# Self attention, cross attention and experts by row tile: the second tile's attention interleaved with the first tile's chain, and no filler matmuls between the quads

### What does this kernel compute?

```python
# self attention: 16 heads of 8, causal
k, q, v = proj(W_key), proj(W_query), proj(W_value)
scores = einsum('bhqd,bhkd->bhqk', q, k) * hd ** (-0.5)
weight = softmax(where(causal, scores, -inf))
out = einsum('bhqk,bhkd->bhqd', weight, v)
out = einsum('bto,po->btp', out, W_proj) * W_proj.shape[-1] ** (-0.5)
...
# cross attention: 16 heads, 32 context rows
scores = where(mask == 0, -1e-09, einsum('bhqk,bhck->bhqc', Q, K) / sqrt(DK))
x = einsum(softmax(scores), V) @ wo.T + bo
...
# experts: a shared one and 8 gated ones (top 2), hidden width 512, silu
shared = silu(x @ shared_w1.T) @ shared_w2.T
gates = softmax over the top 2 of x @ gate_w.T, 0 elsewhere
out = shared + sum_e gates[e] * (silu(x @ experts_w1[e]) @ experts_w2[e].T)
```

### What was edited?

Everything from the projections of the second layer on is done by row tile. There are eight attention steps instead of four quads: the four quads of tile 0, then the four of tile 1. Keys, queries and values of the second half of the rows are projected between the steps of tile 0. While tile 1 goes through its quads, the chain of tile 0 (weighed values, projection, norm, cross attention) is written between its steps, on every engine; the chain of tile 1 is written between the expert units of tile 0. There are 18 expert units, 9 for each tile; a unit's four expanding matmuls have 128 columns instead of 256. All PSUM results of the chain share the ring of three banks with the scores. The transposed scores and the weighing become 24 matmuls for each quad instead of 16, with the same number of columns in sum. The `keep_warm` fillers of the chain go, and the warming count of the turned maxima is 0 everywhere. All diagonal blocks are masked on GpSimd, ScalarE takes one exponential of 768 columns for a step of tile 0 and two of 896 for a step of tile 1, and the gates' exponential becomes a power of e on GpSimd. ScalarE loads the table of Silu after the last attention exponential, and the tables of Exp and again Silu around the cross exponential of tile 1.

```diff
-    places = []
-    for g in range(QUADS):
-        for u in range(NU):
-            for i in range(GROUPS):
-                places.append(("s", g, u, i))
-                if g >= 1 and u == 0 and i == 1:
-                    places.append(("m", g - 1, 0, 0))
-    places.append(("m", QUADS - 1, 0, 0))
+
+    steps = [(g, u) for u in range(NU) for g in range(QUADS)]
+    between = {
+        0: [[], [], [], [("K", 0)]],
+        1: [[], [], [], [("Q", 0)]],
+        2: [[], [], [], [("K", 1)]],
+        3: [[], [], [], [("Q", 1), ("V", 0)]],
+        4: [[], [], [], [("pvT", 0)]],
+        5: [[("attT", 0)], [("x4", 0)], [], [("x4T", 0)]],
+        6: [[("cs", 0)], [], [], [("pT", 0)]],
+    }
+    places = [("s", 0, 0, i) for i in range(GROUPS)]
+    for n in range(STEPS - 1):
+        more, (g, u) = between[n], steps[n + 1]
+        places += [("s", g, u, 0), *more[0], ("s", g, u, 1), ("m", *steps[n]), *more[1],
+                   ("s", g, u, 2), *more[2], ("s", g, u, 3), *more[3]]
+    places += [("m", QUADS - 1, 1), ("co", 0), ("coT", 0), ("x5", 0), ("pvT", 1), ("x5T", 0), ("attT", 1), ("gate", 0)]
+    places += [(kind, 1) for kind in ("x4", "x4T", "cs", "pT", "co", "coT", "x5", "x5T", "gate")]
     return places
 
...
-            live = live_as(live_bits.bitcast(I32))
-            for g in range(POOL_QUADS):
-                for i, diagonal in enumerate(diagonals(g)):
-                    pool.wait_ge(exp_done, 4 * g + i + 1)
-                    bits = diagonal.bitcast(I32)
-                    pool.tensor_tensor(bits, bits, live[i], ALU.mult).then_inc(live_pool, 1)
-            for k in (4, 5, 6):
-                for u in range(NU):
-                    rstd_of(k, u, slice(u, u + 1))
...
+            def mask_diagonals(n):
+                pairs_ = (slice(0, GROUPS),) if n < QUADS else (slice(0, 2), slice(2, 4))
+                for k, heads in enumerate(pairs_):
+                    pool.wait_ge(exp_done, exps_by(n) - len(pairs_) + k + 1)
+                    bits = diagonals(n, heads).bitcast(I32)
+                    pool.tensor_tensor(bits, bits, live[:, None, None].broadcast_to([P, heads.stop - heads.start, 2, OWN]),
+                                       ALU.mult).then_inc(live_pool, 1)
...
+            for n in range(5):
+                mask_diagonals(n)
+            rstd_of(4, 0, slice(0, 1))
+            for n in range(5, STEPS):
+                mask_diagonals(n)
+            rstd_of(5, 0, slice(0, 1))
+            pool.wait_ge(euler_set, 1)
+            gate_powers(0)
+            rstd_of(4, 1, slice(1, 2))
+            rstd_of(5, 1, slice(1, 2))
+            gate_powers(1)
+            rstd_of(6, 0, slice(0, 1))
+            rstd_of(6, 1, slice(1, 2))
...
+            def exponents(n):
+                if n >= 2:
+                    act.wait_ge(pv_done, n - 1)
+                act.wait_ge(st_ps, n + 1)
+                if n < QUADS:
+                    do(prob[:, n % 2, :, 0:FIRST], banks[:, 4:8, 0:FIRST], ACT.Exp, scale=SCORE_SCALE).then_inc(exp_done, 1)
+                else:
+                    for pair in range(2):
+                        do(prob[:, n % 2, 2 * pair:2 * pair + 2], banks[:, 4 + 2 * pair:6 + 2 * pair, 0:LATER], ACT.Exp,
                            scale=SCORE_SCALE).then_inc(exp_done, 1)
-                    else:
...
+            exponents(0)
+            copy_keys(0)
+            exponents(1)
+            copy_queries(0)
+            exponents(2)
+            copy_keys(1)
+            exponents(3)
+            copy_queries(1)
+            spread_values(source("V", 0)[:, 0:Q], 1).then_inc(copied, 1)
+            copy_weighed(0)
+            exponents(4)
+            copy_turned("attT", 0, attT)
+            act.wait_ge(drained, drained_by("x4", 0))
+            do(x4raw[:], source("x4", 0)[:, 0:P], ACT.Copy).then_inc(copied, 1)
+            exponents(5)
+            copy_turned("x4T", 0, x4T)
+            cross_exponents(0)
+            exponents(6)
+            copy_cross_weights(0)
+            exponents(7)
+            copy_turned("coT", 0, catt)
...
+            copy_weighed(1)
+            copy_turned("x5T", 0, x5T)
+            hidden(0)
+            copy_turned("attT", 1, attT)
+            hidden(1)
+            hidden(2)
+            copy_turned("x4T", 1, x4T)
+            hidden(3)
+            hidden(4)
+            act.preload_act_table(ACT.Exp)
+            cross_exponents(1)
+            act.preload_act_table(ACT.Silu)
+            copy_cross_weights(1)
+            hidden(5)
+            hidden(6)
+            hidden(7)
+            copy_turned("coT", 1, catt)
+            hidden(8)
+            copy_turned("x5T", 1, x5T)
+            for x in range(9, UNITS):
+                hidden(x)
...
+            for n in range(4):
+                g, u = (n + 1) % QUADS, (n + 1) // QUADS
+                row_maxima(g, u, 0)
+                row_maxima(g, u, 1)
+                with_maxima(n, 0)
+                row_maxima(g, u, 2)
+                row_maxima(g, u, 3)
+            row_maxima(1, 1, 0)
+            row_maxima(1, 1, 1)
+            with_maxima(0, 1)
+            row_maxima(1, 1, 2)
+            row_maxima(1, 1, 3)
+            share_of_sums(0)
+            row_maxima(2, 1, 0)
+            row_maxima(2, 1, 1)
+            with_maxima(1, 1)
+            V.bn_stats(stats[:, 3, 0], source("x4", 0)[:, 0:P]).then_inc(drained, 1)
+            dve.wait_ge(drained, drained_by("x4", 0))
+            chain(V.bn_aggr(mv[:, 3, 0], stats[:, 3, 0]))
+            V.tensor_scalar(var[:, 3, 0:1], mv[:, 3, 0:1, 1], EPS * D * D, None, ALU.add).then_inc(var_ready[3], 1)
+            row_maxima(2, 1, 2)
+            dve.wait_ge(copied, copied_by("x4", 0))
+            norm_apply(4, 0, (0,), lambda t: x4raw[:], x4)
+            row_maxima(2, 1, 3)
+            row_maxima(3, 1, 0)
+            cross_scores(0)
+            row_maxima(3, 1, 1)
+            with_maxima(2, 1)
+            cross_maxima(0)
+            row_maxima(3, 1, 2)
+            row_maxima(3, 1, 3)
+            with_maxima(3, 1)
+            cross_sums(0)
+            cross_scaled(0)
...
+            norm_stats(5, (0,), held("x5", 0))
+            norm_apply(5, 0, (0,), held("x5", 0), x5, drained)
+            share_of_sums(1)
+            gate_logits(0)
+            norm_stats(4, (1,), held("x4", 1), EPS * D * D)
+            gate_ranks(0)
+            norm_apply(4, 1, (1,), held("x4", 1), x4, drained)
+            add_expert(0)
+            gate_shares(0)
+            add_expert(1)
+            cross_scores(1)
+            add_expert(2)
+            cross_maxima(1)
+            add_expert(3)
+            cross_sums(1)
+            add_expert(4)
+            cross_scaled(1)
+            add_expert(5)
+            norm_stats(5, (1,), held("x5", 1))
+            add_expert(6)
+            norm_apply(5, 1, (1,), held("x5", 1), x5, drained)
+            add_expert(7)
+            add_expert(8)
+            gate_logits(1)
+            dve.wait_ge(e_added, SLICES)
...
+            norm_stats(6, (0,), lambda t: total[:, t])
+            gate_ranks(1)
+            norm_apply(6, 0, (0,), lambda t: total[:, t], x6)
+            gate_shares(1)
+            for x in range(SLICES, UNITS):
+                add_expert(x)
+            dve.wait_ge(e_added, UNITS)
+            norm_stats(6, (1,), lambda t: total[:, t])
+            norm_apply(6, 1, (1,), lambda t: total[:, t], x6)
...
-            pe.wait_ge(mq_sb, 2)
-            for half in range(2):
+            def take(*place):
+                p = PLACES.index(place)
+                if p >= 3:
+                    old = PLACES[p - 3]
+                    if is_drained(old):
+                        pe.wait_ge(drained, drained_by(*old))
+                    if is_copied(old):
+                        pe.wait_ge(copied, copied_by(*old))
+                return place_bank(p)
...
+            def maxima(g, u, warming):
+                dst = take("m", g, u)
+                for _ in range(warming):
+                    mmul(dst, warm[:, 0:P], warm[:], start=True, stop=True)
+                pe.wait_ge(drained, drained_by("s", g, u, GROUPS - 1))
+                turn(dst[:, 0:P], smax[:, g, u], ident[:]).then_inc(filled, 1)
+
+            def turned(n):
+                g, u = n % QUADS, n // QUADS
+                pe.wait_ge(drained, drained_by("m", g, u))
+                if n >= 1:
+                    pe.wait_ge(exp_done, exps_by(n - 1))
...
+                for t in range(2 * u + 2):
+                    first = max(u * P, t * OWN)
+                    for i in range(GROUPS):
+                        last = mmul(bank[4 + i][:, t * P:t * P + (u + 1) * P - first],
+                                    kT[group(i, GROUP), g // 2, t * P:(t + 1) * P],
+                                    q2[group(i, GROUP), g, first:(u + 1) * P], start=True, stop=True)
+                last.then_inc(st_ps, 1)
...
```

(230 more changed lines are left out.)

461 lines of the change are left out of this document (185 added, 276 removed).

### Where does the old version spend its time?

One profiled execution on the slowest core, in us unless ns is written; L12 is line 12 of the kernel. 1 busy time (PEld: TensorE's weight loads), 2 busy tenths in 40 slices (PEclk: granted clock), 3 DMA queues, 4 the chain that ended last, 5 costly groups with the idle time before them and its releaser, 6 DMA issues.

```text
span 163.6 us, 2976 instructions; the slowest of 8 cores (159.6 to 163.6 us)
## 1 busy us (share of the span) xinstructions
PE 140.1 (86%) x1149; PEld 91.7 (56%) x1149; DVE 83.5 (51%) x273; ACT 69.6 (43%) x131; POOL 37.3 (23%) x57
## 2 busy tenths in 40 slices
PE   0599989699968868989999996998878999999980
PEld 0236446687723424725555543554454899999970
DVE  0073366688696887237773743335964422121134
ACT  3058585223764837423425254311361485323310
POOL 8405048202730001850244251002002000000002
PEclk9999999999995999999999999999999999999998
DMA  4999999910000000000000000000000000000001
GB/s 116 233 308 318 336 348 317 352 69 4 2 0 0 0 0 0 4 0 0 2 2 4 0 4 0 4 0 0 0 0 0 0 4 2 0 0 4 0 0 32
DMA packets 2656, 10.08 MB, mean 62 GB/s; under 512 B 433, under 2 KB 1105, under 8 KB 2258
## 3 DMA queue, kind: packets, MB, share of 16 engines
q1 hardware_dynamic: 2498, 9.62, 18.6%
q10 hardware_dynamic: 144, 0.26, 0.6%
HBM read 9.75 MB, written 0.13 MB: 60 GB/s over the span
## 4 chain that ended last, share of the span: by engine, by line
PE 67%; DVE 15%; issue 6%; ACT 5%; DMA 3%; POOL 2%; POOLq 0%; DVEq 0%; ACTq 0%
PE bank L1372 10%; PE bank L1354 10%; PE bank L1191 7%; PE bank L952 4%; PE bank L1204 4%; PE bank L947 3%; DMA w_in<-in_w_in 3%; PE bank L1165 3%; PE bank L1237 3%; DVE stats L661 2%; PE bank L981 2%; DVE hid_mem L816 2%; DVE hmax L820 1%; ACT decay_mem L447 1%; PE bank L1329 1%
## 5 line engine op out<-in xcount | busy, mean ns | idle before, releaser
L391 POOL TENSOR_TENSOR rstd<-var,minus_half 128x2 f32<-128x2 f32 (+1 forms) x12 | 7.5, 624 | 86.6 <-DVE var L666 86.4
L849 DVE CUSTOM_DVE_ANT_0 level_mem<-bank,s_pack_sel 128x256 bf16<-128x256 f32 (+1 forms) x32 | 16.5, 555 | 13.7 <-PE bank L1191 13.6
L447 ACT ACTIVATE level_mem<-bank 128x512 f32<-128x512 f32 (+2 forms) x30 | 12.6, 435 | 22.0 <-PE bank L1354 16.9
L947 PE MATMUL bank<-warm 128*128 128x512 bf16 x78 | 20.4, 395 | 0.0
L1372 PEld LDWEIGHTS bank<-experts,level_mem 128*128 128x128 f32 x144 | 18.6, 191 | 1.0 <-ACT level_mem L447 0.2
L1372 PE MATMUL bank<-experts,level_mem 128*128 128x128 f32 x144 | 18.9, 276 | 0.0
L1354 PE MATMUL bank<-x5T,experts 128*128 128x256 f32 x72 | 18.5, 382 | 0.0
L1191 PE MATMUL bank<-chan_mem 32*128 32x256 f32 (+1 forms) x64 | 16.3, 521 | 1.0 <-DVE smax L849 1.0
L930 DVE SCALAR_TENSOR_TENSOR hq_mem<-bank,gates,hq_mem 128x128 f32<-128x128 f32 x16 | 5.6, 350 | 18.7 <-PE bank L1372 18.7
L447 ACT ACTIVATE decay_mem<-bank 128x896 f32<-128x896 f32 (+1 forms) x12 | 9.3, 809 | 12.1 <-PE bank L1204 10.1
L1354 PEld LDWEIGHTS bank<-x5T,experts 128*128 128x128 f32 x72 | 12.4, 191 | 1.5 <-ACT x5T L447 0.5
(11 more groups left out here) (244 smaller groups left out, 251.5 us busy)
## 6 DMA issues: line engine op xcount, KB each, us to landing
experts<-in_w SPq DMA_DIRECT2D x3, 1536.0 KB, 21.6
s_pack_ffn<-in_pack_ffn SPq DMA_DIRECT2D x1, 768.0 KB, 10.9
s_pack_cross<-in_pack_cross SPq DMA_DIRECT2D x1, 748.0 KB, 13.1
s_pack_lev<-in_pack_lev SPq DMA_DIRECT2D x1, 576.0 KB, 8.6
s_pack_mem<-in_pack_mem SPq DMA_DIRECT2D x1, 560.0 KB, 12.0
s_pack_att<-in_pack_att SPq DMA_DIRECT2D x1, 512.5 KB, 14.2
s_pack_out<-in_pack_out SPq DMA_DIRECT2D x1, 448.0 KB, 9.6
s_pack_bc<-in_pack_bc SPq DMA_DIRECT2D x1, 320.0 KB, 6.7
```

Of the source, the lines that this page charges most:

```text
L391: pool.tensor_tensor(rstd[:, k - 1, tt], var[:, k - 1, tt], minus_half[:, tt], ALU.pow).then_inc(rstd_ready[k - 1], 1)
L447: return nc.scalar.activation(out_, in_, func, **kw)
L849: V.tensor_tensor_reduce(out=masked_scores[:, p % 4, 0:keys], in0=place_bank(p)[:, 0:keys], in1=tri_q[:, T - keys:], scale=1.0, scalar=NEG ...
L947: mmul(bank[free][:], warm[:, 0:P], warm[:], start=True, stop=True)
```

### How long did it take before?

| | |
|---|---|
| time, median of 3 runs | 165.64 us (164.66 to 165.94) |
| the profiled execution | 165.39 us; span of its slowest core 163.6 us, of all cores 159.6 to 163.6 us |
| TensorE matmul busy | 140.1 us (86%) |
| VectorE busy | 83.5 us (51%) |
| ScalarE busy | 69.6 us (43%) |
| GpSimd busy | 37.3 us (23%) |
| chain that ended last | PE 67%, DVE 15%, issue 6%, ACT 5%, DMA 3%, POOL 2% |

### What was expected?

TensorE was taken to bound the kernel from 70 us on; at most 17.5 us to save, less 1.5 us of extra matmuls and 9 us of waits, gave 7 us saved: 158.6 us, range 153.5 to 164.5 us.

### Faster or slower?

The edit cost 13.2% of the run time.

The changed kernel takes 187.92 us (median of 4 runs, 186.23 to 189.29) against 165.23 us for the kernel before: 1.132 times the time, 95% interval 1.120 to 1.145. The forecast was 158.6 us, faster; the kernel is slower by 22.7 us. The profiled execution, the longest of the four, took 189.29 us; its slowest core, core 5, has a span of 187.5 us.

The account below looks back on a forecast made before the run.

Parts of the forecast that it names:

- The granted clock stays up: From 70 us on: the sum has no term for a falling clock; only the rival names one.
- its rival: Engines' orders interlock: eight steps 1.5 us more each, expert units 0.3; clock falls in a gap; about 169 us; slower 0.09.
- The fillers between the quads are time to be won (5.67 us): In the quads, 5.67 of TensorE's 33.58 busy us are fillers, not work; removing them makes room for the other tile's work.
- The real work stays as it is, plus 1.5 us: Quads, chain and experts: TensorE's real work 71.2 us, plus 1.5 us for more matmuls in turned scores and weighing.
- The waits cost 9 us: TensorE waits: 3 to 4 us beside VectorE, 3 us before tile 0's experts, 2 to 3 us in them; 9 us summed.
- An expert unit of 128 columns costs 0.89 us: Experts: four expanding matmuls of 128 columns cost 0.89 us, against 0.87 us for two of 256; experts stay near 32 us.

### Why was the prediction wrong?

The main cause of the slowdown is the clock of TensorE. In the changed kernel it fell to 1.2 GHz at about 70 us on the slowest core, whose span is 187.5 us, and came back at 138 to 139 us; in the 63.4 us from 70.6 to 134 us, all at that level, TensorE was busy for 62.29 us. At the full clock the same instruction order is no slower than before: with two fillers for each attention step, a core that kept the clock at 1.000 had a span of 158.7 us, one of the same run with a mean clock of 0.908 had 173.3 us, and the best core of the kernel before 159.6 us. The low clock added 32.2 us to TensorE's busy time (113.3 against 81.1 us in the table below).

The time from 66 us to the end can be taken apart from these windows: of core 0 of the kernel before, then of its fillers alone, then the same of core 0 with two fillers a step. The columns are the span, then busy time and records of PE, PEld, DVE, ACT and POOL (with the fillers those that have any), then the granted clock, the DMA share and GB/s.

```profile
66.00:122.50 56.50, 50.75 (x449) 27.39 (x444) 32.49 (x104) 20.03 (x36) 12.79 (x18) 1.00 0.00 1
122.50:159.60 37.10, 32.55 (x220) 30.28 (x220) 10.47 (x41) 13.43 (x21) 1.09 (x2) 0.98 0.02 5
...
66.00:122.50 56.50, 11.88 (x44) 3.53 (x44) 0.00 (x0) 1.00 0.00 1
...
66.00:114.70 48.70, 46.04 (x520) 26.23 (x523) 25.93 (x91) 17.74 (x35) 14.82 (x17) 1.00 0.01 2
114.70:158.70 44.00, 38.51 (x322) 36.46 (x322) 17.81 (x67) 15.28 (x26) 5.42 (x6) 1.00 0.01 4
...
66.00:114.70 48.70, 3.49 (x10) 0.99 (x16) 1.00 0.01 2
```

In us (real work is TensorE's busy time less the fillers; the rest is its idle time, the end after the last expert unit with it):

| | real work | fillers | idle | sum |
|---|---|---|---|---|
| before, core 0 | 71.4 | 11.9 | 10.3 | 93.6 |
| two fillers a step, core 0, full clock | 81.1 | 3.5 | 8.1 | 92.7 |
| after, core 5 | 113.3 | 0 | 8.2 | 121.5 |

Six of the 16 filler records are missing in the second row, and 0.8 us of its idle time stands at them.

Point by point:

- *The granted clock stays up.* This is the step that failed, and it alone turns the sign. The sum of the prediction held the clock at its high level throughout and had no term for it. It counted the clock only in its rival, as something that a gap of TensorE would bring, and priced the whole of that rival at about 169 us. That price doesn't close either: eight steps at 1.5 us and 18 expert units at 0.3 us are 17.4 us, which in place of the 9 us of forecast waits gives 167.0 us and leaves 2 us for the clock, and on top of them gives 176.0 us. There was no gap on the slowest core: the clock fell inside a slice of 1 us in which TensorE's busy time was 1.00 us, after score and transposed-score matmuls of 32 rows. With four fillers of 32 rows for each step the clock fell as early, and the kernel took 199.4 us (one run); with the same number of fillers of 128 rows it held past 90 us on every core of the profiled run, and the kernel took 179.3 us. The section on HAM oscillation of the Trainium skill's page "TensorE: Matmul & The Clock Gate" puts the fall down to idle gaps of TensorE; here the measurement goes the other way, with 62.29 of 63.40 us busy at the low clock.
- *The fillers between the quads are time to be won (5.67 us).* This failed twice. 4.24 us of them are the quads' own (the rest belongs to the chain behind them). They held the clock: the kernel before without them took 171.3 us (one run), with its slowest core at 0.50 from 82 to 100 us. In that kernel a gap isn't ruled out as the reason, as TensorE was busy for only 3.2 to 3.5 of the 4 us before these falls. And they stood in waits: the three cores of that run that kept the clock needed 159.6 to 161.4 us, and with the fillers the cores need 159.6 to 163.6 us.
- *The real work stays as it is, plus 1.5 us.* Measured at the full clock it is 81.1 us against 71.4 us, so 9.7 us more. The term was sized by the greater number of transposed scores and weighing matmuls, and left out the plain scores. Plain and transposed scores together kept TensorE busy for 20.7 us before and 27.6 us now, 24.7 us where the third and fourth score matmuls of a step stand side by side again. The weighing takes 6.0 us against 5.7 us. The plain scores by themselves took 16.3 us before, 23.1 us now, as two of them on different row groups had run side by side (1.08 us for two, 1.12 us for one) and the new order puts the transposed scores and some matmuls of tile 0's chain between them. By the section on packing small matmuls of the same page of the Trainium skill, matmuls on different row groups of the array run at once; the trace agrees, with these two numbers.
- *Both together.* The order that parts the score matmuls also brings the clock down. Whether it is the lone matmuls themselves or the place of the transposed scores, which moved with them, is not told apart. With only their pairs put back the kernel took 178.7 us, with only the fillers 175.0 us, with both 165.2 us, with neither 187.9 us.
- *The waits cost 9 us.* More than twice what they were. The prediction left the end after the last expert unit out of this term; without it (4.0 us, 4.5 us before) TensorE stood for 4.1 us at the full clock: 1.0 us up to 106.5 us (0.8 us of it where filler records are missing), 1.7 us from there to tile 0's first expert unit, 1.4 us in the experts, where 3 to 4, 3 and 2 to 3 us were forecast. Two of the waits that were named are in the chain: the norm ahead of tile 0's first unit, and the table loads around tile 1's cross exponential, for which TensorE stood 0.8 us. At the full clock this error and that of the real work nearly cancel: 7 us of forecast saving, less 8.2 us of real work more than forecast, plus 4.9 us of waits less, less the 3.5 us of fillers, is about nothing, and the core measured 0.9 us less than the best core before.
- *An expert unit of 128 columns costs 0.89 us.* Measured 0.89 us. Tile 0's first unit began at 114.7 us on the core that kept the clock, 7.8 us before it did on before's core 0 (122.5 us), and the experts with tile 1's chain took 44.0 us against 37.1 us. So the interleaving brings the experts forward as forecast, by more than it lengthens them: with pairs and two fillers a step, the cores at the full clock need 156 to 157 us against 159.6 us. It is worth some 3 us on a core, and the clock takes it back several times over.

What stays open: why, with fillers and pairs, one core still loses the clock in some runs, and which order would hold it on all. What is shown is that this attention stretch of mostly 32-row matmuls loses it with TensorE busy, that full-height fillers put the fall off and 32-row ones (one run) don't. Float32 alone isn't enough to lose it, as the experts are float32 matmuls of 128 rows and stand at 0.99 with TensorE busy for 38.51 of 44.10 us. The rule behind it isn't shown: more full-height fillers, two more ahead of one or of four later score matmuls, left the fall at 92 to 99 us on six of eight cores.

### What carries over to other kernels?

Before taking out filler matmuls, look at what remains between them: where it is matmuls of a few rows, a busy TensorE isn't a protected clock, and the low clock nearly doubles the matmuls that follow (2.07 us for a score matmul of 1.12 us). Matmuls on different row groups belong side by side in program order; here the interleaving that parted them cost time at the full clock and brought the clock down earlier. When a kernel's cores differ by 10 us, read the granted clock of each core in slices before any wait.

### What did the runs show of the hardware?

- The clock fell with TensorE at 1.00 busy, and stayed at 0.50 until 138 us, through work that filled TensorE for 62.29 of 63.40 us. It came back in the slice from 138 to 139 us, right behind eight records of full-height matmuls of the cross attention's values (136.2 to 138.3 us); that they brought it back is not shown.
- At the low clock a pair of 512-column score matmuls takes 2.08 us and a single one 2.07 us; at the high clock 1.08 to 1.22 us and 1.12 us.
- The same kernel on eight cores at once loses the clock on some and not on others: 158.7 us at 1.000 beside 173.3 us at 0.908 in one run.
